# Feed-forward rows transposed by one DMA from SBUF to SBUF instead of TensorE

### What is the reference?

```python
h = concatenate([tok(x), txt], axis=1)            # 32 x 273 x 192
h = h + attn(layernorm(h))
# patch tokens of the feed-forward part, 192 -> 768 -> 192
u = layernorm(h)
patch_out = gelu(u @ fc1_w.T + fc1_b) @ fc2_w.T + fc2_b
h = h + patch_out                                 # class tokens: gated experts
```

### What does the change do?

The twelve transposes on TensorE (`turn2`) and the two VectorE copies of each step (`keep_columns2`) are gone. SyncE issues one transposing DMA per step from `v2` to `xt2`, for step c+1 at the start of its step c, before the store of step c-1. `xt2` holds twelve blocks of 128 columns, in the order of the columns of `v2`, and `fc1` reads them with a stride. `fc1` waits for the DMA's semaphore, and so does ScalarE before it overwrites `v2`.

```diff
-        xt2 = sb("xt2", [128, 2, 3, 512], F16)
+        xt2 = sb("xt2", [128, 2, 12, 128], F16)
...
+            def turn2(s):
+
+                b = s % 2
+                if not valid(s, last_step):
+                    return
+                n, m = tiles(s)
+                eng.wait_ge(v2hi_ready, s + 1)
+                eng.wait_ge(v2lo_ready, 2 * (s + 1))
+                if after(s, 2):
+                    eng.wait_ge(f1_done, (s - 1) * KH)
+                eng.dma_start_transpose(xt2[:, b, 0:3 * n, :],
+                                        v2[:, b, 0:n, :].rearrange("p k w -> p (k w)")).then_inc(xt2_there[b], 16)
+
             def step(c):
                 s = c
+                turn2(c + 1)
                 if valid(s - 1, last_step):
                     n, m = tiles(s - 1)
                     eng.wait_ge(y_ready, tiles_before(s - 1) + n)
...
-            def turn2(c):
...
-                for k in range(n):
-                    for j, src in enumerate((v2[0:m, b, k, 0:128], v2[0:m, b, k, FLO1:FW], v2[0:m, b, k, 128:FLO1])):
-                        mm = eng.transpose(ps_t2[k // 2][:, k % 2, j, 0:m], src, ident[0:m, 0:m])
-                    if k % 2 or k == n - 1:
-                        mm.then_inc(t2_done, 1)
...
-                eng.wait_ge(xt2_ready, pairs_before(s) + (n + 1) // 2)
+                eng.wait_ge(xt2_there[b], 16 * (s // 2 + 1))
                 if s == 0:
+                    eng.wait_ge(hb_ready, NB)
...
-                X = xt2[:, b]
+                X = xt2[:, b].rearrange("p (a k) n -> p k a n", k=3)
...
-                    eng.matmul(out, w1hi[:, 0, w], X[:, 0, 0:N], start=True, stop=False)
+                    eng.matmul(out, w1hi[:, 0, w], X[:, 0, 0:n, 0:m], start=True, stop=False)
...
             def step(c):
-                turn2(c + 1)
                 fc1_products(c)
                 fc2_products(c - 1)
...
                 if after(n, 2):
-                    eng.wait_ge(t2_done, pairs_before(n - 1))
+                    eng.wait_ge(xt2_there[b], 16 * (n // 2))
                 eng.copy(v2[0:m, b, 0:k, 0:D], x2[0:m, b, 0:k, :]).then_inc(v2hi_ready, 1)
...
-            def keep_columns2(c):
...
-                    eng.tensor_copy(xt2[:, b, :, 2 * m * j:2 * m * j + w * m].rearrange("p k (a n) -> p a k n", a=w),
-                                    ps_t2[j][:, 0:w, :, 0:m]).then_inc(xt2_ready, 1)
```

More of the change, by code:

```diff
@@ L199, in build @@
         ps_o, ps_oc = bank[4], bank[5]
-        ps_t2 = [bank[b][:, :].bitcast(F16)[:, 0:768].rearrange("p (a k n) -> p a k n", a=2, k=3) for b in (0, 1)]
         ps_f1 = [bank[2], bank[6], bank[7]]
@@ L288, in build @@
         h2b_ready = sem("h2b_ready")
-        t2_done = sem("t2_done")
-        xt2_ready = sem("xt2_ready")
+        xt2_there = [sem(f"xt2_there{b}") for b in range(2)]
         f1_done = sem("f1_done")
@@ L692, in fc1_products @@
                         eng.wait_ge(k_gelu, 3 * {4: (4, 2, 3), 5: (7, 8, 6), 6: (10, 8, 9)}[s][q])
-                    out = ps_f1[q % 3][:, 0:N]
+                    out = ps_f1[q % 3][:, 0:N].rearrange("p (a n) -> p a n", a=n)
                     w = slice(128 * q, 128 * q + 128)
-                    eng.matmul(out, w1hi[:, 0, w], X[:, 0, 0:N], start=True, stop=False)
[L696 to L699, removed]
+                    eng.matmul(out, w1hi[:, 0, w], X[:, 0, 0:n, 0:m], start=True, stop=False)
+                    eng.matmul(out, w1hi[:, 0, w], X[:, 2, 0:n, 0:m], start=False, stop=False)
+                    eng.matmul(out, w1lo[:, 0, w], X[:, 0, 0:n, 0:m], start=False, stop=False)
+                    eng.matmul(out, w1hi[:, 1, w], X[:, 1, 0:n, 0:m], start=False, stop=False)
+                    eng.matmul(out, w1lo[:, 1, w], X[:, 1, 0:n, 0:m], start=False, stop=True).then_inc(f1_done, 1)
             def fc2_products(c):
@@ L1383, in step @@
                     statistics(n)
-                if not (c == -1):
-                    keep_columns2(c + 1)
                 if coming:
@@ L1481, in _ @@
                              LN_SLOT + 2: lambda: moments(1), LN_SLOT + 3: lambda: normalise2(1, 1),
-                             LN_SLOT + 4: lambda: moments(2), LN_SLOT + 5: lambda: normalise2(2, 0),
-                             NB - 2: lambda: keep_columns2(0)})
+                             LN_SLOT + 4: lambda: moments(2), LN_SLOT + 5: lambda: normalise2(2, 0)})
             def columns_and_dots():
```

### Where does the old version spend its time?

How to read it: one execution, slowest core, us unless ns; L and a number is a source line. 1 busy time by engine, 2 the same in 40 slices (tenths; PEclk the granted TensorE clock), 3 DMA queues, 4 the chain that set the end, 5 groups by cost and what they waited for, 6 DMA issues and landing times.

```text
span 487.1 us, 10974 instructions
## 1 busy us (share of the span) xinstructions
PE 448.8 (92%) x4154; PEld 373.7 (77%) x4154; DVE 323.7 (66%) x928; ACT 263.7 (54%) x523; POOL 176.7 (36%) x283
## 2 busy tenths in 40 slices
PE   7598999999999988977989999999999999998995
PEld 7488888888898877864657968867977777776775
DVE  0767666666665678876779855763667777788552
ACT  1244444444444466447865674674377766645670
POOL 2423333333333236677153513322333334435100
PEclk9999999999999999999999989999999999999998
DMA  7653333433333322000398100000000000000001
GB/s 251 227 188 90 110 114 109 114 118 106 111 111 101 107 84 72 9 11 6 87 241 299 70 1 32 34 2 34 34 2 34 34 33 34 34 34 34 32 28 54
DMA packets 16931, 39.31 MB, mean 81 GB/s; under 512 B 2781, under 2 KB 7393, under 8 KB 16559
## 3 DMA queue, kind: packets, MB, share of 16 engines
q1 hardware_dynamic: 16879, 38.62, 25.3%
HBM read 30.66 MB, written 7.94 MB: 79 GB/s over the span
## 4 chain that ended last, share of the span: by engine, by line
PE 52%; issue 2%; ACT 0%; DVE 0%; ACTq 0%; DVEq 0%
PE bank L720 7%; PE bank L722 7%; PE bank L721 7%; PE bank L695 5%; PE bank L696 5%; PE bank L697 5%; PE bank L699 5%; PE bank L698 5%; PE bank L671 2%; PE bank L774 2%; PE bank L757 1%; PE bank L755 1%; PE bank L561 0%; DVE x L1197 0%; PE bank L544 0%
## 5 line engine op out<-in xcount | busy, mean ns | idle before, releaser
L1364 DVE SCALAR_TENSOR_TENSOR glo<-g,up,ghi 128x512 f16<-128x512 f32 (+2 forms) x108 | 83.3, 779 | 53.8 <-ACT ghi L900 53.7
L891 ACT ACTIVATE g<-bank,b_sb,down 128x512 f32<-128x512 f32 (+2 forms) x108 | 80.9, 752 | 60.5 <-PE bank L699 53.5
L720 PE MATMUL bank<-w2hi,ghi 128*128 128x192 f16 (+2 forms) x414 | 101.9, 246 | 0.0
L721 PE MATMUL bank<-w2lo,ghi 128*128 128x192 f16 (+2 forms) x414 | 101.8, 246 | 0.0
L722 PE MATMUL bank<-w2hi,glo 128*128 128x192 f16 (+2 forms) x414 | 101.8, 246 | 0.0
L900 ACT ACTIVATE ghi<-g,up 128x512 f16<-128x512 f32 (+2 forms) x108 | 75.1, 698 | 0.0
L488 PE MATMUL bank<-wtok_sb,xa_sb 128*128 128x192 f32 x384 | 69.4, 331 | 2.0 <-DVE hs L1153 2.0
L849 ACT CAST v<-x 128x384 f16<-128x384 f32 x32 | 16.4, 512 | 89.2 <-DVE x L1197 89.2
L488 PEld LDWEIGHTS bank<-wtok_sb,xa_sb 128*128 128x128 f32 x384 | 61.7, 190 | 2.3 <-issue 2.3
L1039 POOL TENSOR_TENSOR v<-x,v 128x512 f16<-128x512 f32 (+2 forms) x18 | 20.5, 1136 | 84.8 <-ACT v L883 84.8
L561 PE MATMUL bank<-v,pp 128*128 128x193 f16 x160 | 37.1, 247 | 8.3 <-issue 6.5
(11 more groups left out here) (196 smaller groups left out, 1045.1 us busy)
## 6 DMA issues: line engine op xcount, KB each, us to landing
xa_sb<-in_xa SPq DMA_DIRECT2D x32, 384.0 KB, 3.2
xb_sb<-in_xb SPq DMA_DIRECT2D x16, 384.0 KB, 3.1
out_ab<-h SPq DMA_DIRECT2D x16, 384.0 KB
ain_sb<-in_ain SPq DMA_DIRECT2D x2, 1440.0 KB, 12.6
aout_sb<-in_aout SPq DMA_DIRECT2D x1, 2880.0 KB, 20.7
hs<-in_txtb SPq DMA_DIRECT2D x32, 45.0 KB
attn_c<-ac SPq DMA_DIRECT2D x32, 25.6 KB
w1st<-in_fc SPq DMA_DIRECT2D x1, 768.0 KB, 5.9
```

Of the source, the lines that this page charges most:

```text
L720: eng.matmul(out, hi, w2hi[:, q, :], start=(q == 0), stop=False)
L721: eng.matmul(out, hi, w2lo[:, q, :], start=False, stop=False)
L891: eng.activation(g32[:, q % 3, 0:N], ps_f1[q % 3][:, 0:N], ACT.Gelu, bias=b1_sb[:, q:q + 1], scale=down[:, 0:1]).then_inc(gelu_done, 1)
L1364: eng.scalar_tensor_tensor(glo[:, c % 2, q, 0:N], g32[:, q % 3, 0:N], up[:, 3:4], ghi[:, c % 2, q, 0:N], ALU.mult, ALU.subtract).then_inc( ...
```

### How fast was the old version?

| what | value |
|---|---|
| time, median of 3 (lowest to highest) | 492.64 us (490.69 to 494.83) |
| the profiled execution's own time | 488.95 us |
| its span | 487.1 us |
| TensorE busy | 448.8 us (92%) |
| VectorE busy | 323.7 us (66%) |
| ScalarE busy | 263.7 us (54%) |
| GpSimd busy | 176.7 us (36%) |
| mean granted TensorE clock | 0.99 |

### What was predicted before the run?

TensorE was taken to bound the feed-forward steps; 18.5 us lost at step 2 less 11.5 us gained from removed transposes and late rows made 7 us slower, 499 us, with 8 in 10 between 490 and 512 us.

### Faster or slower?

Run time went up by 3.7%.

The changed kernel takes 511.49 us (median of 4 runs, 509.57 to 512.24) against 493.21 us for the kernel before (median of 4 runs): a ratio of 1.0369, with a 95% interval of 1.0315 to 1.0424. It is 18.3 us slower. The profiled execution of the changed kernel has a span of 508.9 us.

A forecast was written before the change was run, and what follows sets the result against it.

The forecast's parts named there:

- a stall of 12.5 us against 12 us of gain: Before step 2: if the transposing DMA landed at about 261 us, stall and gain would meet, giving 492 us.
- The loss at step 2: First product of step 2 moves from 248.5 to about 267 us, its DMA landing behind the class loads: 18.5 us lost.
- The gain: Feed-forward steps: fourteen later transpose sets leave TensorE, 9.4 us, plus about 2 us for late rows: 11 to 12 us.
- ten sets of 0.67 us: Part of the fourteen later sets of twelve TensorE transposes, each forecast to save 0.67 us, 9.4 us for all fourteen.
- the 2 us for late rows: Near the end, TensorE's wait before its transposes for late rows would go, an estimated gain of about 2 us.
- TensorE bounds the regular steps: Feed-forward steps: TensorE busy through all of a 15 us stretch at full clock, VectorE and ScalarE about half of it.
- the 9 us that would have gated every step: Far side: a transposing DMA taking over 9 us would gate every step, and the time would pass 510 us.
- VectorE's copies: Feed-forward steps: the copies leave VectorE, which does not bound; no gain was counted for them.
- The way named for not being slower: At step 2 the DMA overtakes the loads' last packets, landing at about 261 us: 12.5 us stall, 12 us gain, 492 us.

### Why the prediction had the sign right and the size wrong

The prediction was 499 us, 7 us slower than before; it is 18.3 us slower. The mechanism was the forecast one, a stall before step 2 behind the class loads, but both terms of the sum were mis-sized: the loss was 28.0 us and not 18.5, the gain 6.2 us and not 11.5. The span of the profiled execution grew by their difference, 21.8 us (508.9 - 487.1). The measured time lies just inside the stated range, 490 to 512 us, which says little for the sum. (Two of its small sums are off by under 1 us: 492.64 + 7 is 499.6, and a stall of 12.5 us against 12 us of gain gives 493 us, not 492.)

**The main cause.** The transposing DMA of feed-forward step 2 stands in SyncE's in-order queue behind about 6.6 MB of loads for the class experts, and TensorE waits 26.45 us for it with nothing else to do. With this DMA issued ahead of the loads, and the later half of the loads (the experts' second weights and the attention parts `acp`) moved behind that of step 3, the kernel took 483.97 us in place of 511.49, 1.5% under the kernel before. The kernel before with the same half of its loads issued later took 492.96 us, no change against 493.54 us. So it is neither the loads nor the transposing DMA alone, but the order of the two.

**The loss at step 2, forecast 18.5 us, was 28.0 us; this is the step that failed.** The first product of step 2 started at 276.50 us in place of 248.47. The prediction took its DMA to land at about 267 us, 7 us after the queue took the last load. Two parts were missing.

First, the loads begin 4.0 us later. SyncE's first issue of the experts' weights, before and after:

```profile
240.53 0.83 SPq L451 DMA_DIRECT2D ain_sb<-in_ain  x2
```

```profile
244.52 0.83 SPq L449 DMA_DIRECT2D ain_sb<-in_ain  x2
```

Of that, 1.4 us arose ahead of attention slot 29, where the kernels do not differ and executions scatter by up to 2.5 us; 2.6 us is a wait that was not in the prediction at all. ScalarE may overwrite the row buffer of step 0 only when the DMA of step 0 has landed, and that DMA is issued behind SyncE's waits for the attention; TensorE's transposes had read the buffer earlier. ScalarE stood for 3.12 us. With the DMAs of steps 0 and 1 issued two slots sooner, the stretch from the end of attention slot 29 to that of slot 31 went from 19.84 to 17.35 us (17.25 before). The time fell from 511.49 to 507.51 us, by more than this stretch explains.

Second, the DMA landed 12.8 us after its issue at 263.64 us, not 7. The windows of the kernel before show the tail of the loads that it would have to sit through; the last two columns are the busy share of the DMA engines and GB/s:

```profile
262.00:264.00 2.00, 2.00 (x13) 0.94 (x11) 1.93 (x8) 0.66 (x1) 1.07 (x1) 1.00 0.97 305
264.00:266.00 2.00, 2.00 (x11) 0.94 (x10) 1.90 (x11) 1.70 (x4) 0.00 (x0) 1.00 0.61 170
266.00:268.00 2.00, 2.00 (x11) 0.93 (x10) 2.00 (x8) 1.08 (x2) 0.62 (x1) 1.00 0.49 142
268.00:270.00 2.00, 2.00 (x22) 1.66 (x20) 1.15 (x2) 1.99 (x4) 1.40 (x1) 1.00 0.43 160
270.00:272.00 2.00, 2.00 (x28) 2.00 (x25) 2.00 (x7) 2.00 (x5) 0.00 (x0) 1.00 0.15 56
```

The loads do not end at 264 us, where the full share ends; for some 6 us more the share is 0.61 falling to 0.43. The estimate of 267 us did not allow for this tail. But the bulk of the transposing DMA came only at its end: with the loads of the attention parts alone taken out from ahead of it (0.82 of the 6.6 MB), the wait fell from 26.45 to 18.0 us and the time to 503.38 us. The sizes of the packets tell the two apart in the changed kernel's trace: the attention parts move as 544 packets of 1544 bytes, which start between 265.6 and 274.5 us, and the transposing DMA of step 2 as 1536 packets of 256 bytes. Of these, 295 start before 269 us, none from 269 to 272 us, and 908 only after 275 us. The DMA lines of the changed kernel from 269 to 272 us, and from 275 to 276 us:

```profile
DMA packets 256, 0.37 MB, mean 124 GB/s; under 512 B 16, under 2 KB 256, under 8 KB 256
```

```profile
DMA packets 971, 0.33 MB, mean 328 GB/s; under 512 B 940, under 2 KB 940, under 8 KB 971
```

The attention parts fill 119 and 68 partitions. The Trainium skill bears on it ("DMA: Bandwidth & Descriptors", section "Why a DMA increments its semaphore by 16 and not by 1"): a DMA runs on the largest number of engines, up to 16, that divides the slowest dimension of both its ends. By that rule 119 partitions give 7 engines, an estimate of 7/16 = 0.44 of the share; the trace of the kernel before agrees, with 0.49 and 0.43 in the two windows from 266 to 270 us. That just these engines held the transposing DMA was not measured.

**The gain, forecast 11 to 12 us, was 6.2 us.** From step 6 on it came as forecast: 8.45 us (170.29 - 161.84), against 8.7 us for ten sets of 0.67 us and the 2 us for late rows. The 0.67 us for each set was right: regular steps went from 13.09 to 12.42 us. So was the 2 us for the late rows near the end (before, TensorE waited 2.35 us ahead of its transposes there). Between steps 2 and 6 the forecast had 4 x 0.67 = 2.7 us of gain, and there were 2.22 us of loss (70.56 us in place of 68.34). Of these missing 4.9 us, 1.6 us are waits for ScalarE's class GELU, which TensorE's transposes had covered. The waits of TensorE, first of the kernel before, then of the changed one:

```profile
PE bank L695 <- ACT gt L922: 0.3, 1, 0.3
```

```profile
PE bank L689 <- ACT gt L915: 1.9, 2, 1.0
```

The rest goes with the clock. After its long wait TensorE does the first ten products of step 2 at 0.43 us each instead of 0.22, 2.1 us more in all. Without the long wait, in the run with that DMA ahead of the loads and the later half of the loads moved, it was 14.08 us from the start of step 2 to that of step 3, of which 1.17 us is a wait for the next DMA: the other 12.91 us are the 13.59 us of before less one set of transposes. And around the class products before step 4 the low level lasts longer than before: from the start of step 4 to that of step 5 it was 19.61 us, 18.93 before, where 0.67 us less was forecast. Windows of the kernel before, then of the changed one (the granted clock is third from the end; 0.50 is the 1.2 GHz level, 1.00 the 2.4 GHz level):

```profile
278.00:280.00 2.00, 2.00 (x17) 2.00 (x16) 1.73 (x9) 0.78 (x4) 1.16 (x1) 0.80 0.00 0
280.00:282.00 2.00, 2.00 (x16) 1.79 (x16) 0.66 (x2) 0.72 (x3) 0.17 (x1) 0.50 0.00 0
282.00:284.00 2.00, 2.00 (x9) 0.89 (x8) 0.72 (x5) 0.60 (x1) 1.12 (x2) 0.85 0.00 0
```

```profile
307.00:309.00 2.00, 2.00 (x17) 2.00 (x15) 1.69 (x11) 1.06 (x5) 1.49 (x2) 0.77 0.92 175
309.00:311.00 2.00, 1.23 (x6) 1.04 (x5) 0.00 (x0) 0.72 (x3) 1.06 (x2) 0.50 0.00 0
311.00:313.00 2.00, 1.86 (x5) 0.74 (x6) 0.00 (x0) 0.00 (x0) 0.00 (x0) 0.50 0.05 8
313.00:315.00 2.00, 2.00 (x7) 0.69 (x5) 0.00 (x0) 0.78 (x1) 0.00 (x0) 0.53 0.00 0
```

In both, the clock falls during the class products. Before, TensorE went straight on to its transposes and had full clock again within the window from 282 to 284 us; after, it first stood for 0.91 us waiting for ScalarE, and the low level lasted until just before 315 us. No run took the clock apart from that wait, so the split between the two is read from the rows only.

**What was right.** TensorE bounds the regular steps. The transposing DMA lands in time there, 4.1 us after its issue, far under the 9 us that would have gated every step; so the time passed 510 us, but not in the way that the prediction named for that. VectorE's copies were worth nothing on the path of the regular steps, which lost just the 0.67 us of the transposes. The way named for not being slower, a DMA that overtakes the loads' last packets, did not happen: some of its packets did start among them, but the products need all.

### What carries over to other kernels?

A transfer that takes work off a busy engine joins an in-order queue: list all that stands ahead of it there, with its bytes, and read when that is wholly drained, the tail at half share included. Issue the transfer ahead of bulk loads that nobody needs yet. Moving one DMA ahead was not enough here, since the next one was then held (499.93 us); with the later half of the loads put behind that one too, 3.7% slower became 1.5% faster. Issuing the transposing DMAs from another engine's queue was not tried. A buffer that was free as soon as the fast engine had read it is now free only when the DMA has landed, so look also for who waits to overwrite it.

### What did the runs show of the hardware?

A transposing DMA of 128 x 1536 float16 values from SBUF to SBUF (384 KB) landed 3.8 us after its issue at steps 0 and 1, where only stores of up to 26 KB were issued just ahead of it. In the later steps, where a store of 384 KB was issued 0.44 us ahead, it took 4.1 us (the median). Its issue took 1.5 us. An ordinary load of the same 384 KB from HBM (`xa_sb`) landed after 3.3 us in the same trace. The Trainium skill ("Advanced Engine Details and Errata", section "X-Bar Transpose (TRN2)") says that transposing DMAs are as fast as regular ones; the trace shows 0.5 to 0.8 us more, over another path.

It moves small packets. Those under 512 bytes went from 2781 to 29853, which is 1504 more for each of the 18 steps on average, as the line of the changed kernel's page has them:

```profile
DMA packets 44000, 46.06 MB, mean 91 GB/s; under 512 B 29853, under 2 KB 34465, under 8 KB 43631
```

The queue did not take transfers without end: behind the loads, SyncE stood for 14.39 us at the second `acp` load, and in the run with those loads moved away it stood for 15.64 us at the transposing DMA itself. An eighth of the bytes held the DMA behind them for a third of its wait.
